# Node stage of a four-part graph network: first and last normalization moved to rows beside the layer steps, and the pass that fills the destination rows folded into layer 0

## The diff under test

`dense_chain` keeps only the four layer steps in its sequence (400 instead of 600). The first normalization of a chunk is computed on rows before its chunk is turned: VectorE adds and takes `bn_stats`/`bn_aggr`, GpSimd takes the root by a power and scales, SyncE stores these rows as the first table, TensorE turns them, VectorE copies them into `x2`. One chunk is prepared in this way every fourth step, 40 steps ahead. The last step is likewise done once in four steps: product, gelu, sum, turn to rows in the same PSUM bank, statistics on VectorE, root on GpSimd, scaling on ScalarE, store. Row buffers of the layer outputs are three instead of four and without a tag column. `fill_rows` is gone: in layer 0, `attend_rows` gathers the destination rows of a chunk ahead of its source rows, turns them in the same PSUM bank, copies them to `xd` and stores them from there.

The diff, cut to the new parts (the removed lines are those of the kernel above):

```diff
-def fill_rows(nc, g, table):
...
+SLOTS = 10
+CONVS = LAYERS - 1
+SETS = SLOTS * CONVS
 LQ = 7
+YR = LQ + 1
...
+        STEPS = range(-SETS, NSEQ + SETS + CONVS + 8)
+        def chunk_of(n):
+            return n // SETS * SLOTS + n % SLOTS
+        def layer_of(n):
+            return n % SETS // SLOTS
+        def is_step(n):
+            return 0 <= n < NSEQ
+        def first_at(n):
+            k, r = divmod(n + SETS, CONVS)
+            return k if r == 0 and 0 <= k < NCH else None
+        def last_at(n):
+            k, r = divmod(n - SETS - 2, CONVS)
+            return k if r == 0 and 0 <= k < NCH else None
...
+            def load(k):
+                after(sp, total_ready, k - 2)
+                sp.dma_start(x1_in[:, k % 3, :, :], rows_of(x1, k)).then_inc(x1_loaded[k % 3], 16)
+                after(sp, tagged, k - 2)
+                sp.dma_start(agg_in[:, k % 3, :, :], rows_of(agg, k)).then_inc(agg_loaded[k % 3], 16)
+            for k in range(2):
+                load(k)
+            for n in STEPS:
+                if (k := first_at(n)) is not None and k + 2 < NCH:
+                    load(k + 2)
+                if (k := first_at(n - 2)) is not None:
+                    sp.wait_ge(first_ready, k + 1)
+                    sp.wait_ge(tagged, k + 1)
+                    sp.dma_start(rows_of(g.table[0][0:N, :], k), first_rows[:, k % 3, :, :]
+                                 ).then_inc(first_stored[k % 3], 16)
                 m = n - LQ - 2
+                if is_step(m):
                     sp.wait_ge(o_copied, m + 1)
+                    sp.dma_start(rows_of(g.table[layer_of(m) + 1][0:N, :], chunk_of(m)), out_rows[:, m % 3, :, :]
+                                 ).then_inc(stored[m % 3], 16)
+                if (k := last_at(n - 4)) is not None:
+                    sp.wait_ge(last_ready, k + 1)
+                    sp.dma_start(rows_of(g.table[LAYERS][0:N, :], k), last_rows[:, k % 2, :, :]
+                                 ).then_inc(last_stored[k % 2], 16)
...
+            def turn(k):
+                pe.wait_ge(first_ready, k + 1)
+                after(pe, x2_ready, k)
                 for j in range(4):
+                    t = nc.tensor.transpose(t_ps[:, j * NP:j * NP + NP], first_rows[:, k % 3, j, 0:D],
+                                            g.ident[0:NP, 0:NP])
...
+                c = chunk_of(n)
                 after(pe, squared, n - 1)
+                if layer_of(n) == 0:
+                    pe.wait_ge(x2_ready, c + 1)
                 else:
+                    pe.wait_ge(h_ready, n - SLOTS + 1)
+                nc.tensor.matmul(y_ps[:, n % 2, 0:CHUNK], wc[:, layer_of(n), :], x_of(n), start=True, stop=True
...
+            def last_product(k):
+                after(pe, last_ready, k)
+                pe.wait_ge(h_ready, k // SLOTS * SETS + (CONVS - 1) * SLOTS + k % SLOTS + 1)
+                nc.tensor.matmul(last_ps[:, 0:CHUNK], w_sb[:, LAYERS - 1, :], xb_of(k), start=True, stop=True
+                                 ).then_inc(pre_ready, 1)
+            def last_turn(k):
+                pe.wait_ge(sum_ready, k + 1)
+                for j in range(4):
+                    t = nc.tensor.transpose(last_turned[:, j, :], z_sb[:, k % 2, j * NP:j * NP + NP], g.ident[:, :])
+                t.then_inc(last_turned_ready, 1)
...
+            for n in STEPS:
+                if is_step(n):
                     project(n)
+                if is_step(n - 1):
                     measure(n - 1)
+                if (k := first_at(n - 2)) is not None:
+                    turn(k)
+                if (k := last_at(n)) is not None:
+                    last_product(k)
+                if is_step(n - LQ):
                     spread(n - LQ)
+                if is_step(n - LQ - 2):
                     put(n - LQ - 2)
+                if (k := last_at(n - 1)) is not None:
+                    last_turn(k)
...
+            def last_gelu(k):
+                act.wait_ge(pre_ready, k + 1)
+                after(act, last_turned_ready, k - 1)
+                nc.scalar.activation(z_sb[:, k % 2, :], last_ps[:, 0:CHUNK], ACT.Gelu,
+                                     bias=b_sb[:, LAYERS - 1:LAYERS]).then_inc(z_ready, 1)
+            def last_normalize(k):
+                act.wait_ge(last_norm_ready, k + 1)
+                after(act, last_stored[k % 2], 16 * (k // 2))
+                for j in range(4):
+                    t = nc.scalar.activation(last_rows[:, k % 2, j, :], last_turned[:, j, :], ACT.Identity,
+                                             bias=last_norm[:, k % 2, 3, j:j + 1], scale=last_norm[:, k % 2, 1, j:j + 1])
+                t.then_inc(last_ready, 1)
...
+            def norm(mv, out, link):
+                nc.gpsimd.tensor_scalar(out[:, 2, :], mv[:, :, 0], -1.0, None, ALU.mult)
+                link(nc.gpsimd.tensor_scalar(out[:, 0, :], mv[:, :, 1], EPS, None, ALU.add))
+                link(nc.gpsimd.tensor_tensor(out[:, 1, :], out[:, 0, :], minus_half[:, :], ALU.pow))
+                return nc.gpsimd.tensor_tensor(out[:, 3, :], out[:, 2, :], out[:, 1, :], ALU.mult)
+            def first(k):
+                pool.wait_ge(first_measured, k + 1)
+                after(pool, first_ready, k)
+                link(norm(first_mv[:, k % 2, :, :], first_norm, link))
+                after(pool, first_stored[k % 3], 16 * (k // 3))
+                after(pool, t_ready, k - 2)
+                for j in range(4):
+                    t = nc.gpsimd.tensor_scalar(first_rows[:, k % 3, j, 0:D], total[:, k % 2, j, :],
+                                                first_norm[:, 1, j:j + 1], first_norm[:, 3, j:j + 1], ALU.mult, ALU.add)
+                t.then_inc(first_ready, 1)
+            def last_root(k):
+                pool.wait_ge(last_measured, k + 1)
+                after(pool, last_ready, k - 1)
+                norm(last_mv[:, k % 2, :, :], last_norm[:, k % 2, :, :], link_last).then_inc(last_norm_ready, 1)
+            link(nc.gpsimd.memset(minus_half[:, :], -0.5))
+            for n in STEPS:
+                if (k := first_at(n)) is not None:
+                    first(k)
+                if (k := last_at(n - 2)) is not None:
+                    last_root(k)
...
+            def measure(x, stats, mv):
+                for j in range(4):
+                    t = nc.vector.bn_stats(stats[:, j, :], x[:, j, :])
+                link_stats(t)
+                for j in range(4):
+                    t = nc.vector.bn_aggr(mv[:, j, :], stats[:, j, :])
+                return t
+            def first(k):
+                dve.wait_ge(x1_loaded[k % 3], 16 * (k // 3 + 1))
+                dve.wait_ge(agg_loaded[k % 3], 16 * (k // 3 + 1))
+                after(dve, first_ready, k - 1)
+                x = total[:, k % 2, :, :]
+                nc.vector.scalar_tensor_tensor(out=x, in0=x1_in[:, k % 3, :, :], scalar=2.0,
+                                               in1=agg_in[:, k % 3, :, 0:D], op0=ALU.mult, op1=ALU.add
+                                               ).then_inc(total_ready, 1)
+                after(dve, first_stored[k % 3], 16 * (k // 3))
+                nc.vector.tensor_copy(first_rows[:, k % 3, :, D], agg_in[:, k % 3, :, D]).then_inc(tagged, 1)
+                dve.wait_ge(total_ready, k + 1)
+                after(dve, first_measured, k)
+                measure(x, first_stats, first_mv[:, k % 2, :, :]).then_inc(first_measured, 1)
+            def copy_turned(k):
+                dve.wait_ge(t_ready, k + 1)
+                after(dve, sum_ready, k - 3 * SLOTS + 1)
+                nc.vector.tensor_copy(x2_of(k), t_ps[:, 0:CHUNK]).then_inc(x2_ready, 1)
+            def last_sum(k):
                 dve.wait_ge(z_ready, k + 1)
+                nc.vector.tensor_tensor(z_sb[:, k % 2, :], z_sb[:, k % 2, :], x2_of(k), ALU.add).then_inc(sum_ready, 1)
+            def last_stat(k):
+                dve.wait_ge(last_turned_ready, k + 1)
+                after(dve, last_norm_ready, k - 1)
+                after(dve, last_measured, k)
+                measure(last_turned, last_stats, last_mv[:, k % 2, :, :]).then_inc(last_measured, 1)
...
+                dve.wait_ge(activated, n + 1)
+                after(dve, o_ready, n - SLOTS + 1)
+                if layer_of(n) == 0:
+                    after(dve, pre_ready, chunk_of(n) - 2 * SLOTS + 1)
+                nc.vector.tensor_tensor(xb_of(chunk_of(n)), x_of(n), u_sb[:, n % 3, :], ALU.add).then_inc(h_ready, 1)
+            for n in STEPS:
+                b, r = divmod(n - BATCH - 1, BATCH)
+                if r == 0 and 0 <= b < NSEQ // BATCH:
+                    root(b)
+                if is_step(n - LQ):
                     scale(n - LQ)
+                if (k := last_at(n)) is not None:
+                    last_sum(k)
+                if (k := first_at(n)) is not None:
+                    first(k)
+                if is_step(n - LQ - 1):
                     keep(n - LQ - 1)
```

(173 more changed lines are left out.)

148 lines of the change are left out of this document (27 added, 121 removed).

## What the kernel has to compute

```python
x = _layernorm(x + _L0_gnn_ref(...))          # hypergraph convolutions
x = _layernorm(x + _L1_gnn_ref(x, src, dst))  # L1: x + segment_sum(x[src], dst)
x = _layernorm(x + _L2_gnn_ref(x, ...))       # L2: below
x = _layernorm(x + _L3_gnn_ref(x, ...))
# _L2_gnn_ref
res = x
for i in range(4):
    h = conv(res, src, dst, Wq[i], Wk[i], Wv[i], Ws[i], ...)  # attention over edges, plus res @ Ws[i] + bs[i]
    res = h = gelu(layernorm(h, ln_g[i], ln_b[i])) + res
h = gelu(conv(h, ..., Ws[4], ...))
```

## Baseline

| | us |
|---|---|
| median of 3 runs | 10391.51 |
| lowest, highest | 10378.7, 10395.44 |
| the profiled execution | 10388.75 |
| its span | 10387.0 |

### Profiler output for the unedited kernel

The page is one execution under the profiler, slowest core; times in us unless marked ns, Lnnn a source line. Parts: engine busy times, 40 slices in busy tenths (PEclk is TensorE's granted clock), DMA queues, the critical chain, the costliest instruction groups (busy, mean ns, idle before and its releaser), DMA issues. The chain is left out here.

```text
span 10387.0 us, 107916 instructions
## 1 busy us (share of the span) xinstructions
PE 5858.7 (56%) x32411; PEld 4566.3 (44%) x32411; DVE 3759.7 (36%) x11027; ACT 3227.9 (31%) x6514; POOL 4123.8 (40%) x4265
## 2 busy tenths in 40 slices
PE   0122122211014999999999278788787887665220
PEld 0121112110013777777777246566565665444220
DVE  8311111114611334433343034455454454332229
ACT  1011111112402555555555123333233332111006
POOL 0376777777874000000000643231432313334769
PEclk9855555555556999999999578888888888777555
DMA  0433433325622222222222323333333333222229
GB/s 21 158 110 108 116 109 112 86 65 153 200 65 77 84 84 85 85 85 84 85 84 78 100 72 79 83 96 91 95 100 87 94 93 88 75 74 64 64 77 275
DMA packets 759082, 996.88 MB, mean 96 GB/s; under 512 B 103122, under 2 KB 527345, under 8 KB 758635
## 3 DMA queue, kind: packets, MB, share of 16 engines
q1 hardware_dynamic: 639212, 745.28, 24.3%
q0 software_dynamic: 119424, 245.90, 8.9%
HBM read 534.17 MB, written 456.62 MB: 95 GB/s over the span
## 5 line engine op out<-in xcount | busy, mean ns | idle before, releaser
L1052 POOL DMA_INDIRECT fill_in<-rows,index x196 | 185.0, 944 | 2549.7 <-DVEq L1036 2488.2
L1707 POOL DMA_INDIRECT att_rows<-rows,redirect x784 | 760.9, 970 | 1047.5 <-PE att_t L1811 843.5
L1285 PEld LDWEIGHTS dense_st_ps<-mean_col,dense_sq 128*125 128x125 f32 x4800 | 609.0, 189 | 328.7 <-issue 319.8
L1295 PE MATMUL dense_rb_ps<-ident,dense_rstd 125*128 125x125 f32 x4800 | 684.5, 287 | 3.6 <-DVE dense_u_sb L1430 3.6
L1430 DVE TENSOR_TENSOR dense_u_sb<-dense_y_sb,dense_rb_ps 128x500 f32<-128x500 f32 x500 | 336.3, 673 | 912.5 <-PE dense_rb_ps L1295 912.5
L1295 PEld LDWEIGHTS dense_rb_ps<-ident,dense_rstd 125*128 125x128 f32 x4800 | 612.8, 196 | 50.4 <-issue 48.7
L1285 PE MATMUL dense_st_ps<-mean_col,dense_sq 128*125 128x1 f32 x4800 | 565.0, 239 | 23.2 <-DVE dense_v L1083 23.2
L707 PE MATMUL fturned<-ident,frows 128*128 128x128 f32 x196 | 54.6, 434 | 696.6 <-DMA frows<-h,fsource_rows 696.6
L1363 ACT ACTIVATE dense_u_sb<-dense_u_sb,dense_gb 128x500 f32<-128x500 f32 x400 | 321.5, 804 | 340.5 <-DVE dense_u_sb L1430 340.5
L1370 ACT ACTIVATE dense_out_rows<-dense_o_ps 125x512 f32<-125x512 f32 x600 | 349.3, 582 | 202.8 <-PE dense_o_ps L1306 176.1
L1756 PE MATMUL att_small<-heads,att_query 128*128 128x4 f32 x1960 | 303.4, 278 | 186.6 <-DVE att_v L1083 66.7
(11 more groups left out here) (425 smaller groups left out, 16182.4 us busy)
## 6 DMA issues: line engine op xcount, KB each, us to landing
rows<-dense_out_rows SPq DMA_DIRECT2D x500, 250.0 KB
att_seg<-seg_rows SPq DMA_DIRECT2D x245, 256.0 KB
rows<-att_out_rows SPq DMA_DIRECT2D x196, 256.0 KB
att_cross<-cross_row SPq DMA_DIRECT2D x196, 256.0 KB, 3.8
att_cont<-cont_row SPq DMA_DIRECT2D x245, 128.0 KB, 4.0
agg_d<-bzero SPq DMA_DIRECT2D x50, 515.6 KB
dense_agg_in<-agg_d SPq DMA_DIRECT2D x100, 257.8 KB
rows<-dense_out_rows SPq DMA_DIRECT2D x100, 257.8 KB
```

The lines of the kernel that those rows point to most:

```text
L1285: t = nc.tensor.matmul(st_ps[0:NP, i:i + 1], sq[:, n % 2, j * NP:j * NP + NP], g.mean_col[:, 0:1], start=True, stop=True)
L1295: t = nc.tensor.matmul(rb_ps[:, j * NP:j * NP + NP], rstd[:, b % 2, i:i + 1].to_broadcast([NP, P]), g.ident[0:NP, 0:NP], start=True, stop= ...
L1707: nc.gpsimd.indirect_dma_start(out=rows[:, n % 2, u, :], out_offset=None, in_=table, in_offset=bass.IndirectOffsetOnAxis(ap=source[:, t:t ...
```

## On the chip

New time over old: 0.9642, so faster.

| | before | after |
|---|---|---|
| median of the runs, us | 10393.48 (4 runs) | 10027.3 (4 runs) |
| lowest, highest, us | 10378.7, 10398.77 | 9986.56, 10034.87 |
| span of the profiled execution, us | 10387.0 | 9984.5 |

The ratio is 0.9642, 95% interval 0.9614 to 0.967: 366 us less by the medians. The trace of the changed kernel is that of its fastest run, and the two spans differ by 402 us. The forecast was 9,500 us, range 9,330 to 9,770. The direction held, but only two fifths of the gain came.

The account below looks back on a forecast made before the run. TensorE was taken to bound the node stage, at 15.7 us per chunk after the change. From 10,391 us, 720 for the node stage and 175 net for the filling pass came off: about 9,500 us, range 9,330 to 9,770.

Parts of the forecast that it names:

- the forecast 720: Node stage: its time was to fall from 2,450 to 1,730 us, 720 us less.
- a floor near 14 us per chunk: Node stage: TensorE's four steps and root work at 12.6 us, transposes and one product about 1.5 us more.
- The allowance for stalls: Node stage: engines stalling one another raise a chunk from near 14 to 15.7 us, 1,570 us in all.
- three evenly loaded engines with lumps of work: Node stage: TensorE near 14 us, VectorE 13.5, ScalarE 13 per chunk, added work lumped into single steps; they stall one another.
- statistics and aggregation of one chunk: Node stage, VectorE: row statistics of four parts with their aggregation, about 1.7 us, twice per chunk.
- the likeliest case: Whole kernel: 10,391 us less 720 in the node stage and 175 for the filling pass, about 9,500 us.
- The strongest way to a slower time: Last normalization: one PSUM bank, four-engine chain and in-order queues hold a chunk to 27 us, about 10,470 us; slower 0.03.
- The start and the end of the stage: Node stage: ten leading chunks before the first product add about 50 us, the last chunks about 110 us.
- The root on GpSimd: Node stage, last chunks: a GpSimd root of 1.66 us in each chunk's chain through four engines.
- The filling pass folded into layer 0: Filling pass and its barrier: 255 us go, 80 us are given back in layer 0, 175 us net.
- given back for layer 0: Layer 0: eight gathers per chunk, about 10 us, and one more turn and copy per step cost 80 us.

## Review

### Why the prediction was wrong

**The main cause.** The kernel took 10,027 us where 9,500 were forecast. The node stage gave 200 us instead of the forecast 720, and the reason is an order inside one engine's program. GpSimd has two small jobs per chunk: the first normalization of a coming chunk, and the root of the last normalization of a finished one. The change puts the first job ahead of the second. GpSimd therefore lets a root that is ready stand, in the timeline for 8.5 us, while it waits for the other chunk's statistics and then scales its rows. ScalarE's scaling and TensorE's next product hang on that root. With the two calls exchanged and nothing else changed the kernel took 9,766 us instead of 10,027, and TensorE's wait before that product fell from 133 to 5 us in 1,200 us. With TensorE's turn of the first-normalized rows, and VectorE's copy of them, moved one step later as well, it took 9,567 us, so 460 of the missing 527 us were a matter of where a few calls stand in the programs.

**That TensorE bounds the node stage, with a floor near 14 us per chunk: right as a floor, wrong as the pace.** Where nothing waits, steps still repeat every 3.05 us, and with both moves (root first, turn later) TensorE was busy 14.8 us per chunk. But in the changed kernel it was idle 4.5 us per chunk between 3800 and 5000 us, and busy 17.3.

**The allowance for stalls, 1.7 us on 14: the term that failed.** The forecast took 15.7 us per chunk, 1,570 us for 400 steps; measured were 20.6 us and 2,061 us. The reason given, three evenly loaded engines with lumps of work, was not the one that counted most. The loads were not that even: VectorE worked 11.0 us per chunk and ScalarE 11.9, where 13.5 and 13 had been summed. One reason is that the mean durations of instructions that overlap were added: statistics and aggregation of one chunk were put at 1.7 us and take 1.25 (0.87 + 0.38). With about 1 us of VectorE work per chunk taken away where GpSimd was not waiting for it (the last normalization's statistics, left out), the time was 9,994 us, 33 us less and within the spread of the runs, and TensorE's wait before the last product stayed at 135 us. With both moves, and all the work still there, a chunk took 16.1 us, near the forecast. What lumps on VectorE did cost is TensorE's wait for its read of a finished batch of sums: 0.85 us per chunk in the changed kernel and 0.8 with both moves, 0.25 before (12.3 us for 49 chunks). The forecast added the durations on each engine and, for the likeliest case, did not walk through the program of GpSimd, the engine with the least work in the stage.

**The clock, which the forecast left out of the new stage.** The granted clock was 0.82 in 3800 to 5000 us, against 0.95 before the change. In one chunk, TensorE stood idle for 2.15 us, and then the eight matmuls that spread the roots took 1.81 us instead of 1.14 and the two passes of a product 1.61 instead of 1.00; behind a wait of 2.45 us two passes took 2.03 us, twice as long, which is the lower of its levels, 1.2 GHz of 2.4. Over the 14 us with the waits the granted clock was 0.76; in the 8 us after them, without a gap, it was 1.00, and the eight matmuls took 1.14 us again. As the waits went, the clock came back: 0.91 with the root served first (2.2 us idle per chunk), 0.96 with the turn later too (1.7 us). TensorE's busy time per chunk fell with it from 17.3 us (953 us for 55 chunks) to about 14.8 (1,077 us for 73), so of the 5.4 us that a chunk became shorter in that stretch about half was idle time and half was the same work at a higher clock. The Trainium skill, in "TensorE: Matmul & The Clock Gate", section "A second HAM failure mode: psum-queue depth-cycling", says of a bf16 kernel with short idles between its groups of matmuls that the clock swings between two levels and that "the *throughput* is degraded by the re-throttle/re-warm cost paid between bursts"; the traces here agree, with 0.82, 0.91 and 0.96 as the waits become fewer.

**The strongest way to a slower time, a chain through four engines around one PSUM bank: the right mechanism, with too little weight.** It was named for a chunk of 27 us, with a chance of 0.03 of any slower time, and left out of the likeliest case. It did act, at 20.6 us, through the in-order queue in the middle of that chain. Its price of 10,470 us leaves out the forecast's own 50 and 110 us for the start and the end of the stage; with them 27 us per chunk come to about 10,630.

**The start and the end of the stage: right to within 30 us.** 50 and 110 us were forecast, 73 and 115 measured. The root on GpSimd, put at 1.66 us in that chain from a root of twice the values, had a power of 1.04 us.

**The filling pass folded into layer 0, 175 us net: right.** From the end of the node stage to layer 1's first gather the time fell from 919 to 731 us, 188 us. With the pass put back and the node stage left changed, the kernel took 10,177 us instead of 10,027, 150 us by the medians and 186 by the profiled executions. Eight gathers per chunk kept GpSimd at about 11.5 us a chunk (5,545 to 6,109 us for 49 chunks) where four had taken 10.3: 62 us given back for layer 0, where 80 were forecast. Much of the second set went into time in which GpSimd had waited before: in layer 0 it stood 262 us for the indices that VectorE redirects, now 84.

**What stays open.** The last 67 us between 9,567 and the forecast 9,500. With both moves the 400 steps take 1,614 us, 44 more than forecast, and the start and the end of the stage 189, 29 more. In that kernel TensorE still waits 60 us in 1,200 for VectorE to read a finished batch of sums of squares (the read stands behind the first-normalization work in VectorE's program) and 51 us before the last product. ScalarE, which frees the bank for that product, waited 39 us there for stores of the layer rows, which have three buffers now instead of four; in the changed kernel it did not wait for them. None of these was taken away. The changed kernel's own runs lie 48 us apart, so differences of 30 to 40 us against it are not counted as effects.

### What to carry to other kernels

When side work is spread over several engines, write down each engine's program for one period and ask of every job that is ready: what stands ahead of it, and what is that waiting for? An engine that is busy a quarter of the time (GpSimd, 317 us of 1,200) can still set the pace if it waits for the later of two inputs first. In the trace this shows as a long idle time before the job that was served first, and none before the one that matters; compare the end of the producer (4419.33 us here) with the start of its consumer (4427.86).

Of two waits in the same step, removing the first may only lengthen the second: one step more of distance was worth at most 43 us alone, not clear of the spread of the runs, and 199 us by the medians after the other wait was gone. And on TensorE the waits here cost more than their length: of the 5.4 us per chunk that came back, about half was the same work at a higher clock. Price both.

### What the runs showed of the hardware that was not expected

GpSimd's power of 125 x 4 values took a median of 1.04 us, over half of a root of 1.9 us; with 125 x 8 values, in the last update of the nodes, it takes 1.66 us in the kernel before. Half the values did not make it half as long. GpSimd's first small read of the statistics took a median 567 ns in the first normalization and 233 ns in the last, the same operation on the same shape. With the last normalization served first the medians were the same, 567 and 233 ns, so it is not the place in the order; what it is was not tried.

As the tag column left the row buffers, the stores of the layer rows in the node stage went from packets of 512 bytes to 2 KB, by the counts: on the page after, packets under 2 KB fell from 527,345 to 277,346 and all packets from 759,082 to 571,556, with 997 and 996 MB moved (500 stores of 500 packets make 250,000, of 125 packets 62,500). ScalarE had waited 26.7 us in all for these stores before the change; whether the time gained anything from it was not tried.
